# A fifth buffer for x and a new order of the mixer steps, in a MetaFormer block on one core of a Trainium2 chip

## The chip, the cores and the metric

The kernel runs on one core of a Trainium2 chip. The core has five engines with their own instruction queues: TensorE (PE, matrix products, with its weight loads shown as PEld), VectorE (DVE), ScalarE (ACT), GpSimd (POOL) and SyncE (SP, which here only issues DMAs). The metric is the device time of one execution in microseconds (us), as a median of several runs.

## The reference

The input x is 32 images of 16 x 16 tokens with 192 channels, in float32. A linear-attention block and a mixture of experts are applied, each with a residual:

```python
def _L0_conv_ref(x, ln_gamma, ln_beta, w_qkv, w_out, b_out, w_piece):
    ...
    xn = (x - mu) * jax.lax.rsqrt(var + LN_EPS) * ln_gamma + ln_beta
    qkv = xn @ w_qkv
    q, k, v = jnp.split(qkv, 3, axis=-1)
    q = jax.nn.relu(q) + EPS_ATTN
    k = jax.nn.relu(k) + EPS_ATTN
    ...
    kv = jnp.einsum('bhnwd,bhnwe->bhnde', k, v)
    kv = jnp.einsum('ij,bhjde->bhide', w_piece, kv)
    out = jnp.einsum('bhnwd,bhnde->bhnwe', q, kv)
    out = out.transpose(0, 2, 3, 1, 4).reshape(B, N, W, H * D)
    return out @ w_out + b_out
...
    x = x + _L0_conv_ref(_ln_c(x), ...)
    t = _to_tokens(x)
    t = t + _L0_ffn_ref(_ln_t(t), ...)
```

The second function has one shared expert and eight routed ones with two active for each token; each expert is a gated layer, silu(x Wg) * (x Wu), followed by Wd.

## The kernel before

Matrix products are taken at float32 precision from two parts of each operand, a rounded high part and the low rest (`xh` and `xl`, `oh` and `ol`, `wa_h` and `wa_l`).

**Stage A, the mixer.** The first stage runs over steps s = -1 to 36, all written out. In step s each engine works on several batches (images) at once, in a fixed order given by a table of pairs (offset, stage): (0, project_kv) means that batch s is projected to k and v. A batch passes through about seven steps. PE's order in a step is: project_kv of batch s, transpose_o of s-2, project_q of s, rank_rows of s-5, route of s-4, mix_kv of s-1, transpose_x of s+1, apply_q of s-1 (first half of the channels), project_out of s-2, transpose_x2 of s-3, apply_q of s-1 (second half).

The stages that matter below are these:

- **x and its normalisation.** SP loads x into `xin`, one of four places; DVE takes `statistics` and `moments`; ACT takes the root (L1010, `std1`); DVE does `invert` and `normalise`, into `xn`; POOL repeats the last 64 columns of `xn` (`repeat_last`, copy at L378). PE transposes it into bank 0 (`transpose_x`, L1085 and L1086), ACT copies it out (`copy_xt`, L968) and makes the high part (`split_x_high`, L974), and DVE the low part (`split_x_low`, L706).
- **Bank 0 is shared.** It also takes the transposes of the attention output (`transpose_o`, L1159), read by ACT (`oh`, L998) and DVE (`split_o`, `ol`, L744), and those of the second normalisation (`transpose_x2`, L1167 and L1168), read by ACT (`x2t`, L1035 and L1036). So `transpose_x` waits for `ol_ok` of batch s-2.
- **The scalings.** The weights over the 16 pieces go into v: `vx` holds 16 scaled copies of `vs`, one instruction for each. POOL makes 6 (L588) and ACT 10 (L978). `vx` has one place, so the scalings of batch s start when mix_kv of batch s-1 is done (`mix_ok[1]`), and mix_kv of batch s waits for all of them.
- **mix_kv** (L1119) is 24 matmuls, in two halves h of 12; DVE's `own_heads` (L733) turns each half into `kvbd` for apply_q.
- **The second half of a batch.** `residual` (L752) adds x; `statistics2`, `moments2`, ACT's root `std2` (L1042), `invert2` and `normalise2` follow; then `route`, and on DVE `add_bias`, `largest`, `experts`, `one_hot` (tile `hot`, L810); POOL counts (`count_rows`, L385 to L394) and scatters the row numbers with four indirect DMAs (L578).
- **Expert weights** arrive in steps 0 to 31, one of four parts in each step (part = s modulo 4). ACT makes the high part (L991); the low part (`split_low`, L374) is made by POOL for parts 0, 1 and 3 and by DVE, after `residual`, for part 2.

The order on DVE and ACT is written out in `step_a` of each engine. Every wait is a semaphore count, `reach(engine, semaphore, value)`; `s.n(k)` is the number of batches that lie before batch s+k.

**Stage B, the experts**, goes over 200 tiles of 128 rows: gathered rows are transposed, go through one expert, and are scattered; the last 64 tiles are those of the shared expert and join everything. Its code stays as it was but for where two small index tables and one view of `xin` lie.

Of the kernel before, what the change touches and what calls it, by code (L numbers as in the profile page):

```python
# [37 lines left out]
ZERO_RUN, ZERO_PARTS = 40, 5  # L38
FILL = TABLE // (P * ZERO_RUN)
# [4 lines left out]
VX_POOL = 6  # L44
# [3 lines left out]
class Step:  # L48
# [20 lines left out]
    def slot(self, k, ring):  # L69
        return (self.u + k) % ring  # L70

    def dma(self, k, ring):

        return self.linear(16 * U // ring, 16 * ((self.u + k) // ring) + 16)
# [35 lines left out]
def metaformer(nc, x, gamma, beta, w_qkv, w_out, b_out, piece_t, wg_s, wu_s, wd_s, wg_r, wu_r, wd_r,  # L110
# [3 lines left out]
    with ExitStack() as ctx:  # L114
# [46 lines left out]
        xin = sb("xin", [P, 4, J * C])  # L161
# [13 lines left out]
        kvbd = sb("kvbd", [HALF, 2, PIECES, HALF])  # L175
# [22 lines left out]
        fill = sb("fill", [P, FILL * ENTRY], I32)  # L198
# [3 lines left out]
        cnt_i = sb("cnt_i", [P, E], I32)  # L202
        need_i = sb("need_i", [P, E], I32)
        need = sb("need", [P, E])
# [6 lines left out]
        fill_i = fill[:, :]  # L211
        zero_u = fill[:, :].bitcast(U32)
# [32 lines left out]
        resg = xin[:, :, 0:C]  # L245
        hh = oh[:, :, :].rearrange("p h t -> p (h t)")[:, 0:FC * P]
        hl = ol[:, :, :].rearrange("p h t -> p (h t)")[:, 0:FC * P]
        tile_ids = sb("tile_ids", [P, 4], U32)
        tile_dest = sb("tile_dest", [P, 4], U32)
# [27 lines left out]
        x_in = sems("x_in", 4)  # L277
# [125 lines left out]
        def _(sp):  # L403
# [41 lines left out]
            def step_a(s):  # L445
# [15 lines left out]
                if s.number() is not None and 0 <= s.number() < ZERO_PARTS:  # L461
                    if s.number() == 0:
                        sp.wait_ge(zero_made, 1)
                    runs = slice(s.number() * ZERO_RUN // ZERO_PARTS, (s.number() + 1) * ZERO_RUN // ZERO_PARTS)
                    sp.dma_start(table.rearrange("(p n q) o -> p n (q o)", p=P, n=ZERO_RUN)[:, runs, :],
                                 zero_u.unsqueeze(1).to_broadcast([P, ZERO_RUN // ZERO_PARTS, zero_run])).then_inc(table_zero, 16)
# [63 lines left out]
        def _(pool):  # L530
# [60 lines left out]
            def repeat_last(rows, ready, done, s, k):  # L591

                reach_alone(pool, pool_passed, (ready, s.n(k + 1)))
                copy_on(pool, rows[:, :, C:CX], rows[:, :, P:C]).then_inc(done, 1)
# [44 lines left out]
        def _(dve):  # L639
# [34 lines left out]
            def statistics(s, k):  # L674
                slot = s.slot(k, 4)
                reach(dve, x_in[slot], s.dma(k, 4))
# [17 lines left out]
            def normalise(s, k):  # L694
                slot, m = s.slot(k, 4), s.slot(k, 2)
# [52 lines left out]
            def residual(s, k):  # L748
# [3 lines left out]
                dve.tensor_tensor(res[:, :], xin[:, s.slot(k, 4), :], proj_ps, ALU.add).then_inc(res_ok, 1)  # L752
# [86 lines left out]
            def step_a(s):  # L839
# [3 lines left out]
                for k, stage in ((-3, moments2), (-3, invert2), (-3, normalise2), (-5, store_gap),  # L843
                                 (1, statistics), (-2, split_o),
                                 (1, moments), (0, q_map), (1, invert), (-4, add_bias), (-5, add_region), (1, normalise),
                                 (-4, largest), (-5, own_ranks), (-1, lambda s, k: own_heads(s, k, 0)), (-4, experts),
                                 (-5, sum_places), (0, k_map), (-1, lambda s, k: own_heads(s, k, 1)),
                                 (1, split_x_low), (-4, one_hot),
# [6 lines left out]
                    if stage is residual and parts(s, 0) and s.slot(0, U) == 2:  # L855
# [100 lines left out]
        def _(act):  # L956
# [18 lines left out]

            def scale_v(s, first, last):
# [15 lines left out]

            def step_a(s):
                if batches(s, -2):
# [12 lines left out]
                if batches(s, 1):  # L1007
                    reach(act, mv_ok, s.n(1 + 1))
                    reach(act, rstd_ok, s.n(1))
                    act.activation(std1[:, :], mv[:, s.slot(1, 2), :, 1], ACT.Sqrt, scale=1.0 + EPS_LN, bias=eps[:, 0:1]).then_inc(std_ok, 1)  # L1010
                if parts(s, 0):
                    split_part(s, 0)
                for part in shared_parts(s, act):
                    split_part(part, 0)
                if batches(s, 0):
# [4 lines left out]
                    scale_v(s, VX_POOL, VX_POOL + 1)  # L1020
                if batches(s, 1):
                    copy_xt(s, 1)
                    split_x_high(s, 1)
                if batches(s, 0):
                    scale_v(s, VX_POOL + 1, PIECES - 3)
                if batches(s, -1):
                    reach(act, orow_ok, s.n(-1 + 1))
                    reach(act, xt_ps_ok, at_most(s.n(1 + 1), BATCH))
                    attended = orow_ps.rearrange("p (j c) -> p j c", j=J)
                    act.activation(o_rows[:, :, 0:C], attended, ACT.Copy)  # L1030
                    act.activation(o_rows[:, :, C:CX], attended[:, :, P:C], ACT.Copy).then_inc(orow_copied, 1)
                if batches(s, -3):
                    reach(act, x2_ps_ok, s.n(-3 + 1))
# [272 lines left out]
```

## Time and profile before

| | us |
|---|---|
| median of 3 runs | 1167.34 (1167.33 to 1167.49) |
| the profiled execution | 1169.01 |
| span of its profile | 1167.2 |
| PE busy in the span | 1049.5 (90%) |
| DVE busy | 833.6 (71%) |
| POOL busy | 611.3 (52%) |
| ACT busy | 573.8 (49%) |

The busy shares are averages over both stages. The first mixer product (L1119) starts at 33.39 us and the last at 435.52; the first transpose of stage B starts at 483.81. The granted clock of TensorE is full but for the first 50 us and the passage between the stages. Start-to-start distances between rows of one engine are used below as what an instruction costs its engine, since successive instructions overlap by some hundredths of a us.

### The profile page before, as it was taken

Reading aid. Unit: us, or ns where it says so; the run is one execution under the profiler, and the core shown is the slowest. Engines: PE = TensorE matmul, PEld = TensorE weight load, DVE = VectorE, ACT = ScalarE, POOL = GpSimd, SP = SyncE. Lnnn points to the kernel's source line nnn. Section 1 sums busy time; section 2 is a strip of 40 time slices with the busy share of each in tenths; the row PEclk is TensorE's granted clock in tenths of the full one; section 3 lists DMA queues with packets and bytes.
Section 4 is the critical chain, followed back from the end, with each engine's and each line's share of the span. In section 5 each row is a group of like instructions: output and inputs, shape, how many; then the busy total and the mean of one; then the engine's idle time right before and its main releaser. Section 6 shows DMA issues by size and latency. Waiting matters only on the chain.

```text
span 1167.2 us, 31379 instructions
## 1 busy us (share of the span) xinstructions
PE 1049.5 (90%) x8681; PEld 911.0 (78%) x8682; DVE 833.6 (71%) x2261; ACT 573.8 (49%) x1378; POOL 611.3 (52%) x904
## 2 busy tenths in 40 slices
PE   2999999999999985399999999999999999999997
PEld 2666665666666653399999999899999999999997
DVE  4688788888888778255555555555555568888888
ACT  2777776777767763133333333333333333433332
POOL 3358888888888876455555555555555530000000
PEclk9999999999999996699999999999999999999999
DMA  2442222222322222122222222222222225555554
GB/s 56 134 134 73 80 84 71 66 72 79 88 63 73 76 68 74 39 65 69 65 67 68 67 68 67 68 67 68 63 67 68 67 67 172 168 166 165 163 166 126
DMA packets 144165, 102.85 MB, mean 88 GB/s; under 512 B 62226, under 2 KB 137300, under 8 KB 144084
## 3 DMA queue, kind: packets, MB, share of 16 engines
q1 hardware_dynamic: 126932, 69.56, 22.0%
q0 software_dynamic: 17152, 32.27, 9.0%
q8 instruction: 43, 0.70, 0.2%
q14 instruction: 38, 0.31, 0.1%
HBM read 62.11 MB, written 39.65 MB: 87 GB/s over the span
## 4 chain that ended last, share of the span: by engine, by line
PE 55%; issue 3%; DMA 1%; DVE 0%; POOL 0%; ACT 0%; SPq 0%; POOLq 0%; DVEq 0%
PE bank L1076 31%; PE bank L1244 15%; PE bank L1255 6%; PE bank L1222 4%; DMA y_rows<-vx,tile_dest 1%; DMA vx<-xn_rows,tile_ids 0%; DMA vx<-xn_rows 0%; POOL table L578 0%; DVE ol L911 0%; ACT oh L1055 0%; DVE vx L936 0%; DVE vx L951 0%; DVE vx L924 0%; DVE vx L946 0%; DVE xl L915 0%
## 5 line engine op out<-in xcount | busy, mean ns | idle before, releaser
L1055 ACT ACTIVATE oh<-bank 128x384 fp32r<-128x384 f32 x200 | 98.2, 491 | 320.0 <-PE bank L1255 318.3
L626 POOL DMA_INDIRECT y_rows<-vx,tile_dest x136 | 133.7, 983 | 169.1 <-DMA y_rows<-vx,tile_dest 108.5
L978 ACT ACTIVATE vx<-vs,piece 128x384 f32<-128x384 f32 x320 | 175.0, 606 | 76.1 <-PE bank L1119 76.1
L931 DVE TENSOR_TENSOR vx<-vx,bank 128x384 f32<-128x384 f32 x200 | 110.8, 554 | 139.4 <-ACT vx L1064 119.2
L1244 PE MATMUL bank<-wd,oh 128*128 (+1 forms) x600 | 175.7, 347 | 2.4 <-DVE ol L911 2.3
L1076 PE MATMUL bank<-wa_h,xh 128*128 (+1 forms) x400 | 153.8, 384 | 26.0 <-issue 26.0
L578 POOL DMA_INDIRECT table<-ids,place x128 | 127.1, 993 | 56.3 <-issue 31.1
L619 POOL DMA_INDIRECT vx<-xn_rows,tile_ids x133 | 128.0, 963 | 48.2 <-issue 38.1
L1064 ACT ACTIVATE vx<-bank 128x384 f32<-128x384 f32 x200 | 98.3, 492 | 99.7 <-PE bank L1076 99.7
L911 DVE TENSOR_TENSOR ol<-bank,oh 128x384 fp32r<-128x384 f32 x200 | 111.5, 557 | 42.7 <-ACT oh L1055 40.0
L946 DVE TENSOR_REDUCE vx<-bank 128x192 f32<-128x384 f32 x200 | 111.4, 557 | 38.7 <-PE bank L1244 38.7
L588 POOL TENSOR_SCALAR vx<-vs,piece 128x384 f32<-128x384 f32 x192 | 128.4, 686 | 15.4 <-PE bank L1119 15.4
L1076 PE MATMUL bank<-wa_h,xl 128*128 (+1 forms) x400 | 136.1, 340 | 0.0
L1076 PE MATMUL bank<-wa_l,xh 128*128 (+1 forms) x400 | 135.9, 340 | 0.0
L1076 PE MATMUL bank<-wb,xl 128*128 (+1 forms) x400 | 135.8, 339 | 0.0
L1076 PE MATMUL bank<-wb,xh 128*128 (+1 forms) x400 | 135.6, 339 | 0.0
L1119 PE MATMUL bank<-vx,ks 128*32 128x512 f32 x768 | 118.0, 603 | 0.0
L733 DVE TENSOR_TENSOR kvbd<-bank,own_head 96x1536 f32<-96x1536 f32 x64 | 111.4, 1740 | 3.6 <-PE bank L1119 3.6
L1076 PEld LDWEIGHTS bank<-wa_h,xh 128*128 128x128 f32 x400 | 76.0, 190 | 33.7 <-issue 33.7
L1244 PEld LDWEIGHTS bank<-wd,oh 128*128 128x128 f32 x600 | 98.3, 191 | 3.2 <-DVE ol L911 3.2
L1222 PE MATMUL bank<-ident,vx 128*128 128x128 f32 x400 | 77.3, 275 | 24.4 <-DMA vx<-xn_rows,tile_ids 22.2
L1255 PE MATMUL bank<-ident,vx 128*128 128x128 f32 x600 | 97.9, 272 | 0.0
(192 smaller groups left out, 2275.1 us busy)
## 6 DMA issues: line engine op xcount, KB each, us to landing
vx<-y_rows SPq DMA_DIRECT2D x64, 192.0 KB, 2.5
vx<-xn_rows SPq DMA_DIRECT2D x64, 128.0 KB, 2.2
xin<-in_x_dram SPq DMA_DIRECT2D x32, 192.0 KB, 2.5
res_rows<-res SPq DMA_DIRECT2D x32, 192.0 KB, 2.7
xn_rows<-xn SPq DMA_DIRECT2D x32, 192.0 KB
xin<-res_rows SPq DMA_DIRECT2D x64, 96.0 KB, 2.1
out_dram<-vx SPq DMA_DIRECT2D x64, 96.0 KB, 1.7
table<-fill SPq DMA_DIRECT2D x5, 832.0 KB, 5.0
```

The costliest lines, as they stand in the source:

```text
L578: pool.indirect_dma_start(table, bass.IndirectOffsetOnAxis(ap=place[:, slot, m:m + 1], axis=0), ids[:, slot, j, c, :].bitcast(U32), None). ...
L588: ins = pool.tensor_scalar(vx[:, :, i, :], vs[:, :, :], piece[:, i:i + 1], 1.0, ALU.mult, ALU.mult)
L619: pool.indirect_dma_start(xg[:, slot, :], None, xn2_rows, bass.IndirectOffsetOnAxis(ap=tile_ids[:, slot:slot + 1], axis=0)).then_inc(xg_in ...
L626: pool.indirect_dma_start(y_rows, bass.IndirectOffsetOnAxis(ap=tile_dest[:, slot:slot + 1], axis=0), yo[:, slot, :], None).then_inc(y_put[ ...
L733: dve.tensor_tensor(kvbd[:, h, :, :].rearrange("p i (g c) -> p i g c", c=PAIR), mix_ps[h][0:HALF, :].rearrange("p (i c) -> p i c", c=PAIR) ...
L911: dve.tensor_tensor(hl[:, :], h_ps[:, 0:FC * P], hh[:, :].bitcast(F32), ALU.subtract).then_inc(b_hl, 1)
L978: ins = act.activation(vx[:, :, i, :], vs[:, :, :], ACT.Copy, scale=piece[:, i:i + 1])
L1076: ins = pe.matmul(out, left, right, start=n == 0, stop=n == len(terms) - 1)
L1119: ins = pe.matmul(mix_ps[h][g * PAIR:(g + 1) * PAIR, :], ks[:, j, c], vx[:, j, :, c], start=j == 0, stop=j == J - 1, tile_position=(0, g * ...
L1222: ins = pe.transpose(bank[0][:, h * P:(h + 1) * P], xg[:, slot, h * P:(h + 1) * P], ident[:, :])
L1244: ins = pe.matmul(y[:, 0:parts * C], left[:, f * P:(f + 1) * P], wd[:, one, f, 0:parts, :].rearrange("p o n c -> p (o n c)"), start=n == 0 ...
L1255: ins = pe.transpose(h_ps[:, r], hid[:, slot, r], ident[:, :])
```

## The change

- `xin` gets five places instead of four. SP loads batch s+3 in step s (and s+2 and s+3 in step -1); it waits for the residual of batch s-2 as before, so the load comes one step earlier relative to its use.
- Room for it is made by putting a constant table, `fill`, into the 32 unused partitions of `kvbd`, and some small index tables into other tiles. The five DMAs that write `fill` to memory in steps 0 to 4 now read 32 partitions with 32 runs each, not 128 with 8.
- POOL makes 5 scalings (`VX_POOL`), ACT 11. POOL no longer repeats the columns of `xn`; ACT does. The low part of weight part 3 goes from POOL to DVE.
- PE's order becomes: project_kv, transpose_o, project_q, route, first half of mix_kv, transpose_x, rank_rows, second half of mix_kv, apply_q (first half), project_out, transpose_x2, apply_q (second half).
- DVE's and ACT's orders change; the core of the diff, without the bookkeeping of semaphores and places:

```diff
-VX_POOL = 6
+VX_POOL = 5
...
-        xin = sb("xin", [P, 4, J * C])
+        xin = sb("xin", [P, 5, J * C])
...
-                if batches(s, 2):
-
-                    reach(sp, res_ok, s.n(2 - 4 + 1))
-                    sp.dma_start(xin[:, s.slot(2, 4), :].rearrange("p (j c) -> p j c", j=J),
-                                 batch_rows(x_rows, s, 2)).then_inc(x_in[s.slot(2, 4)], 16)
+                for k in (2, 3) if s.number() == -1 else (3,):
+                    if batches(s, k):
+                        slot = s.slot(k, 5)
+                        reach(sp, res_ok, s.n(k - 5 + 1))
+                        sp.dma_start(xin[:, slot, :].rearrange("p (j c) -> p j c", j=J),
+                                     batch_rows(x_rows, s, k)).then_inc(x_in[slot], 16)
...
             def step_a(s):
-                if batches(s, 1):
-                    repeat_last(xn, xn_ok, xn_twice, s, 1)
                 if batches(s, 0):
                     scale_v(s, 0)
-                if parts(s, 0) and s.slot(0, U) != 2:
+                if parts(s, 0) and s.slot(0, U) < 2:
                     split_low(pool, pool_passed, s, 0)
...
-                for k, stage in ((-3, moments2), (-3, invert2), (-3, normalise2), (-5, store_gap),
-                                 (1, statistics), (-2, split_o),
-                                 (1, moments), (0, q_map), (1, invert), (-4, add_bias), (-5, add_region), (1, normalise),
-                                 (-4, largest), (-5, own_ranks), (-1, lambda s, k: own_heads(s, k, 0)), (-4, experts),
-                                 (-5, sum_places), (0, k_map), (-1, lambda s, k: own_heads(s, k, 1)),
-                                 (1, split_x_low), (-4, one_hot),
+                for k, stage in ((-3, moments2), (1, statistics), (1, moments), (-3, invert2), (-3, normalise2), (-5, store_gap),
+                                 (1, invert), (1, normalise), (0, q_map), (-2, split_o), (-4, add_bias),
+                                 (-4, largest), (-1, lambda s, k: own_heads(s, k, 0)), (-5, add_region), (-4, experts),
+                                 (-5, own_ranks), (-5, sum_places), (-1, lambda s, k: own_heads(s, k, 1)),
+                                 (1, split_x_low), (0, k_map), (-4, one_hot),
                                  (-2, residual), (-2, statistics2)):
...
-                    if stage is residual and parts(s, 0) and s.slot(0, U) == 2:
+                    if stage is residual and parts(s, 0) and s.slot(0, U) >= 2:
...
-                for k, stage in ((0, project_kv), (-2, transpose_o), (0, project_q), (-5, rank_rows), (-4, route),
-                                 (-1, mix_kv), (1, transpose_x), (-1, lambda s, k: apply_q(s, k, 0)),
+                for k, stage in ((0, project_kv), (-2, transpose_o), (0, project_q), (-4, route),
+                                 (-1, lambda s, k: mix_kv(s, k, 0)), (1, transpose_x), (-5, rank_rows), (-1, lambda s, k: mix_kv(s, k, 1)),
+                                 (-1, lambda s, k: apply_q(s, k, 0)),
                                  (-2, project_out), (-3, transpose_x2), (-1, lambda s, k: apply_q(s, k, 1))):
```

ACT's `step_a` is now: `spread1` of batch s+1 (the root for its normalisation), the copies `oh` and `vs`, the repeated columns of `xn`, the high part of the weights, `copy_xt` and `split_x_high`, five scalings, `copy_x2t`, `copy_attended`, two scalings, `std2`, four scalings.

Three places in the order of the instructions follow. First DVE, from k_map and the second own_heads of a step on, before: `ks` is k_map, `kvbd` own_heads, `xl` split_x_low, `hot` one_hot, `res` residual, and `bn<-res` and `mv` are statistics2 and moments2.

```order
L725 TENSOR_SCALAR ks<-bank 128x192 x2
L733 TENSOR_TENSOR kvbd<-bank,own_head 96x1536
L706 TENSOR_TENSOR xl<-xt,xh 128x512
L810 TENSOR_TENSOR hot<-iota_e,top_i 128x32
L752 TENSOR_TENSOR res<-xin,bank 128x384
L758 BN_STATS bn<-res 128x6 x2
L764 BN_AGGR mv<-bn 128x2 x2
```

And now, in a step with weight part 3, where `bn<-xin` and the second `mv` are statistics and moments of batch s+1:

```order
L727 TENSOR_TENSOR kvbd<-bank,own_head 96x1536
L700 TENSOR_TENSOR xl<-xt,xh 128x512
L719 TENSOR_SCALAR ks<-bank 128x192 x2
L804 TENSOR_TENSOR hot<-iota_e,top_i 128x32
L746 TENSOR_TENSOR res<-xin,bank 128x384
L374 TENSOR_TENSOR wd<-raw,wd 128x3x192
L752 BN_STATS bn<-res 128x6 x2
L758 BN_AGGR mv<-bn 128x2 x2
L673 BN_STATS bn<-xin 128x6 x2
L680 BN_AGGR mv<-bn 128x2 x2
```

`ks` has moved from ahead of the second `kvbd` to behind `xl`, the subtraction for `wd` has come in behind `res`, and the statistics of x stand right behind moments2.

The second place is DVE at the turn of two steps, before: `rstd<-std` is invert, `xn<-xin` normalise, `qs` q_map, `ol` split_o, `logit` add_bias, `top` largest.

```order
L804 TENSOR_TENSOR second<-top 128x2
L679 BN_STATS bn<-xin 128x6 x2
L744 TENSOR_TENSOR ol<-bank,oh 128x256
L744 TENSOR_TENSOR ol<-bank,oh 64x256
L686 BN_AGGR mv<-bn 128x2 x2
L715 TENSOR_SCALAR qs<-bank 96x2x16x8 x2
L692 RECIPROCAL rstd<-std 128x2
L785 TENSOR_TENSOR logit<-bank,bias_e 128x16
L820 TENSOR_TENSOR rank<-bank,region_e 128x16
L700 TENSOR_SCALAR xn<-xin,mv,rstd 128x192 x2
L791 MAX top<-logit 128x8 x2
```

And now:

```order
L798 TENSOR_TENSOR second<-top 128x2
L686 RECIPROCAL rstd<-std 128x2
L694 TENSOR_SCALAR xn<-xin,mv,rstd 128x192 x2
L709 TENSOR_SCALAR qs<-bank 96x2x16x8 x2
L738 TENSOR_TENSOR ol<-bank,oh 128x256
L738 TENSOR_TENSOR ol<-bank,oh 64x256
L779 TENSOR_TENSOR logit<-bank,bias_e 128x16
L785 MAX top<-logit 128x8 x2
L727 TENSOR_TENSOR kvbd<-bank,own_head 96x1536
```

`xn<-xin` stood behind `ol` and `qs`, and now stands ahead of both; the rank rows have moved behind the first `kvbd`.

The third place is ACT, from its first scaling (`vx<-vs,piece`) of a step on, before; `xt<-bank,gb` is copy_xt, `xh` split_x_high, `xn<-bank` copy_attended, `xt<-bank` copy_x2t, `std` std2.

```order
L978 ACTIVATE vx<-vs,piece 128x2x192
L968 ACTIVATE xt<-bank,gb 128x256 x2
L974 ACTIVATE xh<-xt 128x512
L978 ACTIVATE vx<-vs,piece 128x2x192 x6
L1030 ACTIVATE xn<-bank 128x2x192
L1031 ACTIVATE xn<-bank 128x2x64
L1035 ACTIVATE xt<-bank 128x256
L1036 ACTIVATE xt<-bank 64x256
L978 ACTIVATE vx<-vs,piece 128x2x192
L1042 ACTIVATE std<-mv,eps 128x2
L978 ACTIVATE vx<-vs,piece 128x2x192 x2
L998 ACTIVATE oh<-bank 128x256 x2
```

And now, where the second `std` is std1 and `xn<-xn` the repeated columns:

```order
L977 ACTIVATE vx<-vs,piece 128x2x192 x5
L1002 ACTIVATE xt<-bank 128x256
L1003 ACTIVATE xt<-bank 64x256
L996 ACTIVATE xn<-bank 128x2x192
L997 ACTIVATE xn<-bank 128x2x64
L977 ACTIVATE vx<-vs,piece 128x2x192 x2
L1046 ACTIVATE std<-mv,eps 128x2
L977 ACTIVATE vx<-vs,piece 128x2x192 x4
L973 ACTIVATE std<-mv,eps 128x2
L1012 ACTIVATE oh<-bank 128x256 x2
L1019 ACTIVATE vs<-bank 128x192 x2
L1023 ACTIVATE xn<-xn 128x2x64
```

No scaling stands ahead of copy_xt any more, x2t goes ahead of the attended rows, four scalings instead of two follow std2, and std1 comes right behind them, ahead of `oh` and `vs`.

## Rows read from the trace of the kernel before

**Rows 1.** Windows: us, busy us of each engine (x instructions), PEclk, DMA share, GB/s

```profile
56.08:424.43 368.35, 341.95 (x3919) 237.30 (x3918) 311.08 (x1028) 276.15 (x677) 290.67 (x533) 1.00 0.28 81
```

**Rows 2.** Timeline of PE: start, length, instruction (all us) [idle before <- releaser]

```profile
24.85 0.33 PE L1085 MATMUL bank<-ident,xn 128*128 128x128 f32 x1 [2.00 <-POOL xn L378]
...
213.63 3.63 PE L1119 MATMUL bank<-vx,ks 128*32 128x512 f32 x24
...
217.20 0.33 PE L1085 MATMUL bank<-ident,xn 128*128 128x128 f32 x1
...
217.78 0.87 PE L1147 MATMUL bank<-kvbd,qs 96*32 96x96 f32 x32
...
221.11 0.44 PE L1076 MATMUL bank<-qa_h,xh 128*128 128x384 f32 x1
...
223.83 0.63 PE L1159 MATMUL bank<-ident,xn 128*128 128x128 f32 x4 [0.69 <-ACT xt L1036]
...
226.51 3.63 PE L1119 MATMUL bank<-vx,ks 128*32 128x512 f32 x24
```

**Rows 3.** Waits of the 28 steps: us in total, times, longest

```profile
ACT vx L978 <- PE bank L1119: 67.4, 28, 2.7
...
PE bank L1085 <- POOL xn L378: 7.3, 13, 0.8
```

**Rows 4.** Timelines of POOL and DVE around one_hot, and POOL's first scaling of another step

```profile
180.86 1.12 POOL L588 TENSOR_SCALAR vx<-vs,piece 128x384 f32<-128x384 f32 x1
...
181.46 1.55 DVE L810 TENSOR_TENSOR hot<-iota_e,top_i 128x32 f32<-128x32 f32 x1
...
181.96 0.99 POOL L374 TENSOR_TENSOR wa_l<-raw,wa_h 128x384 fp32r<-128x384 f32 x1
...
217.46 0.59 POOL L588 TENSOR_SCALAR vx<-vs,piece 128x384 f32<-128x384 f32 x1 [0.86 <-PE bank L1119]
```

**Rows 5.** Timeline of ACT in the step of rows 2

```profile
217.38 0.61 ACT L978 ACTIVATE vx<-vs,piece 128x384 f32<-128x384 f32 x1 [2.50 <-PE bank L1119]
...
219.49 3.14 ACT L978 ACTIVATE vx<-vs,piece 128x384 f32<-128x384 f32 x6
...
224.09 0.29 ACT L1042 ACTIVATE std<-mv,eps 128x2 f32<-128x2 f32 x1
...
224.27 1.12 ACT L978 ACTIVATE vx<-vs,piece 128x384 f32<-128x384 f32 x2
```

**Rows 6.** Timeline of DVE in the step of rows 2 and the next

```profile
217.69 0.60 DVE L725 TENSOR_SCALAR ks<-bank 128x192 f32<-128x192 f32 x2
...
218.22 1.74 DVE L733 TENSOR_TENSOR kvbd<-bank,own_head 96x1536 f32<-96x1536 f32 x1
...
219.88 0.67 DVE L706 TENSOR_TENSOR xl<-xt,xh 128x512 fp32r<-128x512 f32 x1
...
220.48 0.17 DVE L810 TENSOR_TENSOR hot<-iota_e,top_i 128x32 f32<-128x32 f32 x1
...
220.59 0.54 DVE L752 TENSOR_TENSOR res<-xin,bank 128x384 f32<-128x384 f32 x1
...
221.81 0.25 DVE L764 BATCH_NORM_AGGREGATE mv<-bn 128x2 f32<-128x6 f32 x2
...
225.96 0.75 DVE L744 TENSOR_TENSOR ol<-bank,oh 128x256 fp32r<-128x256 f32 x2
...
226.78 0.71 DVE L715 TENSOR_SCALAR qs<-bank 96x256 f32<-96x256 f32 x2
...
227.42 0.14 DVE L692 RECIPROCAL rstd<-std 128x2 f32<-128x2 f32 x1
...
227.65 0.65 DVE L700 TENSOR_SCALAR xn<-xin,mv,rstd 128x192 f32<-128x192 f32 x2
```

**Rows 7.** Line 374, the low parts of the weights: xcount, ns min/median/max, first and last start

```profile
L374 DVE TENSOR_TENSOR wb<-raw,wb x8: 954/956/1328, 52.2 to 419.4; 64x768 fp32r<-64x768 f32 x8
...
L374 DVE TENSOR_TENSOR wd<-vx,wd x1: 759/759/759, 457.6 to 457.6; 128x576 fp32r<-128x576 f32 x1
```

More of the change, by code:

```diff
@@ L37 @@
 ENTRY = 16
-ZERO_RUN, ZERO_PARTS = 40, 5
-FILL = TABLE // (P * ZERO_RUN)
+FILL_ROWS, ZERO_RUN, ZERO_PARTS = 32, 160, 5
+FILL = TABLE // (FILL_ROWS * ZERO_RUN)
 TILES = TOKENS // P
@@ L69, in slot @@
     def slot(self, k, ring):
-        return (self.u + k) % ring
+        return (self.number() + k if isinstance(self.it, int) else self.u + k) % ring
     def dma(self, k, ring):
+        if isinstance(self.it, int):
+            return 16 * ((self.number() + k) // ring) + 16
         return self.linear(16 * U // ring, 16 * ((self.u + k) // ring) + 16)
@@ L197, in metaformer @@
         place_f = sb("place_f", [P, 2, J * 2])
-        fill = sb("fill", [P, FILL * ENTRY], I32)
         second = sb("second", [P, BATCH, J])
-        cnt_i = sb("cnt_i", [P, E], I32)
-        need_i = sb("need_i", [P, E], I32)
-        need = sb("need", [P, E])
+        cnt_i, need_i = (hot[:, 0, 0, n, :].bitcast(I32) for n in range(2))
+        need = hot[:, 1, 0, 0, :]
         ends = sb("ends", [1, 3, E])
@@ L275, in metaformer @@
         table_zero = sem("table_zero")
[L277 removed]
+        x_in = sems("x_in", 5)
         bn_ok, mv_ok, std_ok, rstd_ok, xn_ok, xn_twice = map(
@@ L974, in split_x_high, with spread1 @@
                 act.activation(xh[:, :, :], xt[:, :, :], ACT.Copy).then_inc(xh_ok, 1)
+            def spread1(s, k):
+                reach(act, mv_ok, s.n(k + 1))
+                reach(act, rstd_ok, s.n(k))
+                act.activation(std1[:, :], mv[:, s.slot(k, 2), :, 1], ACT.Sqrt, scale=1.0 + EPS_LN, bias=eps[:, 0:1]).then_inc(std_ok, 1)
             def scale_v(s, first, last):
@@ L991, in split_part, with copy_attended, copy_x2t @@
                 act.activation(high, src, ACT.Copy).then_inc(high_ok, 1)
+            def copy_attended(s, k):
+                reach(act, orow_ok, s.n(k + 1))
+                reach(act, xt_ps_ok, at_most(s.n(k + 2 + 1), BATCH))
+                attended = orow_ps.rearrange("p (j c) -> p j c", j=J)
+                act.activation(o_rows[:, :, 0:C], attended, ACT.Copy)
+                act.activation(o_rows[:, :, C:CX], attended[:, :, P:C], ACT.Copy).then_inc(orow_copied, 1)
+            def copy_x2t(s, k):
+                reach(act, x2_ps_ok, s.n(k + 1))
+                reach(act, xl_ok, at_most(s.n(k + 4 + 1), BATCH))
+                act.activation(x2t[:, 0, :], xt_ps[:, 0, :], ACT.Copy)
+                act.activation(x2t[0:CB, 1, :], xt_ps[0:CB, 1, :], ACT.Copy).then_inc(x2t_ok, 1)
             def step_a(s):
+                if batches(s, 1):
+                    spread1(s, 1)
                 if batches(s, -2):
@@ L1007, in step_a @@
                 if batches(s, 1):
-                    reach(act, mv_ok, s.n(1 + 1))
-                    reach(act, rstd_ok, s.n(1))
-                    act.activation(std1[:, :], mv[:, s.slot(1, 2), :, 1], ACT.Sqrt, scale=1.0 + EPS_LN, bias=eps[:, 0:1]).then_inc(std_ok, 1)
+                    reach(act, xn_ok, s.n(1 + 1))
+                    act.activation(xn[:, :, C:CX], xn[:, :, P:C], ACT.Copy).then_inc(xn_twice, 1)
                 if parts(s, 0):
@@ L1014, in step_a @@
                     split_part(part, 0)
+                if batches(s, 1):
+                    copy_xt(s, 1)
+                    split_x_high(s, 1)
                 if batches(s, 0):
@@ L1019, in step_a @@
                         act.wait_ge(dve_made, DVE_CONSTANTS)
[L1020 to L1023, printed above, removed]
-                if batches(s, 0):
[L1025 to L1033, printed above, removed]
-                    reach(act, xl_ok, at_most(s.n(1 + 1), BATCH))
-                    act.activation(x2t[:, 0, :], xt_ps[:, 0, :], ACT.Copy)
-                    act.activation(x2t[0:CB, 1, :], xt_ps[0:CB, 1, :], ACT.Copy).then_inc(x2t_ok, 1)
-                if batches(s, 0):
-                    scale_v(s, PIECES - 3, PIECES - 2)
+                    scale_v(s, VX_POOL, VX_POOL + 5)
+                if batches(s, -3):
+                    copy_x2t(s, -3)
+                if batches(s, -1):
+                    copy_attended(s, -1)
+                if batches(s, 0):
+                    scale_v(s, VX_POOL + 5, VX_POOL + 7)
                 if batches(s, -2):
```

50 lines of the change are left out of this document (23 added, 27 removed).

## The prediction

> **What bounds the kernel now.** I read the stretches first. Between the third mixer product and the thirty-first, TensorE is busy for 342 of 368 us at full clock, so this part of stage A is near TensorE's own work but not at it [rows 1]. It holds 28 steps, 368.35 / 28 = 13.155 us each. Stage B and the passage to it keep their code and count as unchanged, within 2 us.
>
> Then one step on PE, start to start [rows 2]: 12.88 us from mixer to mixer, with 0.69 us lost ahead of transpose_o, which waits for x2t on ACT. Without that wait a step is 12.19 us of matmuls. The mean step is 0.28 longer than this one; the waits over the stretch tell why: 7.3 us, 0.26 a step, are lost at transpose_x in 13 of the steps, to the repeated columns that POOL makes behind its scatter [rows 3]. So the prize is at most 28 x 0.96 = 27 us. ACT is not the bound by its work: it waits 67.4 us, 2.4 us a step, for the mixer to free `vx` [rows 3]; it is late because x2t stands behind seven scalings.
>
> **The change, part by part.** Both waits go. x2t now stands behind five scalings, and copy_xt has been done while the second half of the mixer runs. The repeated columns are made by ACT, under 0.3 us where the step still left it 2.4 us, and POOL loses them, one scaling of 0.6 us [rows 4] and the subtraction for `wd`, so it is earlier everywhere. The eleventh scaling costs ACT 0.52 us (six took 3.14) [rows 5], also from the 2.4 us.
>
> The fifth place costs nothing and gives nothing by itself: the load waits for the same residual as before, and what it allows is that statistics and moments stand ahead of std2's answer. Without it, they would wait for the load behind moments2, but the root std1 is asked for only after ACT's last scaling, later still; that covers both cases. The load has the same place in SP's queue and the same wait, so nothing behind it moves. The table writes from 32 partitions are read by nobody before the scatter of step 5; if they took twice as long, the cover would still be four steps.
>
> What the change adds is a longer **ring** through DVE and ACT that did not bind before. Before, std1 was asked for early in the step, and std2 had two scalings behind it. Now transpose_x stands between the halves of the mixer, and it needs bank 0 empty, so it waits for split_o; split_o stands behind q_map and normalise; normalise needs std1; std1 stands behind four scalings, these behind std2, and std2 behind residual and statistics2 of the same step. Residual stands behind split_x_low, k_map, one_hot and the second own_heads, which needs the second half of the mixer. One turn is one step:
>
> - residual to std2: 1.22 to moments2 and 0.25 for it, 1.47 (220.59 to 221.81, and the length of that row) [rows 6];
> - std2 to std1: 0.18 + 4 x 0.52 = 2.26 [rows 5];
> - std1 0.29 (as std2), the reciprocal 0.14 with a hand-over, 0.20 in all, normalise 0.65 less 0.07 of overlap, q_map 0.64, split_o 0.75, the hand-over to PE 0.1: 2.56 [rows 5, 6];
> - the transposes 0.58, rank_rows some 0.06, half a mixer 3.57 / 2 = 1.79: 2.43 [rows 2];
> - to the second own_heads 0.18, and 1.66 for it: 1.84 [rows 2, 5, 6];
> - split_x_low 0.60, k_map 0.53, one_hot 0.11: 1.24 [rows 6].
>
> The sum is 11.80 us. In two of four steps the subtraction for weights now stands on DVE between residual and statistics2: 0.95 for `wb` as before, 0.76 for `wd`, each with 0.04 behind it [rows 7], (0.99 + 0.80) / 4 = 0.45 on average. That is 12.25 us, already a little over PE's 12.19. Ahead of the change nothing hung on this: DVE had slack there, since std2 was asked for late.
>
> **A hold to be added.** One_hot is a tiny instruction that can be held by POOL. In one of four steps it took 1.55 instead of 0.11: it began while POOL's last scaling was running, which had itself been drawn out from 0.59 to 1.12 by split_x_low, and ended only when POOL's next instruction, the subtraction for `wa_l`, was done [rows 4]. Between one_hot and split_x_low there is now k_map, so POOL takes up its scalings again. From the mixer's end: POOL's five scalings start at 0.26 (217.20 to 217.46) and take 4 x 0.59 less some overlap, 2.3, and 1.12 for the one that split_x_low draws out, ending at 3.68; one_hot is ready at 0.18 + 1.66 + 0.60 + 0.53 = 2.97. If it slips in as the fourth scaling ends, at 3.1, the hold is near nothing; if it waits for the fifth, 0.7. I take 0.35, between the two, since the row of 1.55 speaks for a hold and the fourth scaling's end falls on the very time that one_hot is ready. A step is then **12.25 + 0.35 = 12.60 us**.
>
> The Trainium skill, SBUF — State Buffer, section Who interferes with whom, states that a VectorE instruction with two SBUF inputs and a GpSimd instruction that reads SBUF exclude each other, the first to issue holding the ports for its whole length. By that rule a hold is at most the one instruction that runs, and the step 12.25 to 12.95; the row of 1.55 outlasted two of POOL's, so the trace agrees on the lock and not on its end.
>
> **The sum.** 28 x (13.155 - 12.60) = 15.5 us. At the start, transpose_x of the second batch waited 2.00 us for std1 behind ACT's copies [rows 2]; the root now comes first, so I take 2.0 us (0 to 4, as that step's later waits go too or stay). The end of stage A is POOL's scatters in series, unchanged within 2 us. In all 17.5 us. The profiled execution took 1169.0 us (span 1167.2 and 1.8 around it), which gives 1151.5; the median of the runs lies 1.7 lower, so **1150 us**.
>
> **Rivals.**
>
> - *Nothing is held.* The ring turns in 12.25: 28 x 0.905 + 2 = 27.3, 1140 us. For it: the fourth scaling ends just in time, and in the step shown before one_hot followed split_x_low unheld (220.48 to 220.59) [rows 6]. Against it: the row of 1.55, and k_map now in between.
> - *One_hot is held to the end of the fifth scaling every time.* 12.95 a step: 5.7 + 2 = 7.7, 1160 us. For it: the row of 1.55; against it, the unheld one of the rows.
> - *Slower: the hold outlasts POOL's subtraction too.* In the two of four steps with `wa_l` on POOL, which follows the fifth scaling at once, one_hot waits for it as it did in the row of 1.55, another 0.99: 12.95 + 0.50 = 13.45 a step, 8.3 us slower, less 2.0: 1174 us. It decides once the holds are over 0.98 us a step on average. The row speaks for it; against it, that POOL is earlier now and one_hot may come in ahead.
> - *k_map late.* It stands behind split_x_low, and PE's project_kv needs it. Own_heads, split_x_low and k_map end 0.18 + 1.66 + 0.60 + 0.60 = 3.04 after the mixer; PE's work between (before, 3.91 from 217.20 to project_kv at 221.11 [rows 2], 0.58 of it the transposes that have moved) takes 3.33. A margin of 0.3: this costs only where split_x_low is held, and falls within the cases above.
>
> **How the numbers follow.** Forecast 0.40, nothing held 0.24, held once 0.18, slower 0.14, others on either side 0.04. The range takes in the first three with the 2 us of the start and of the end: 1138 to 1164. A run tells 0.2%, 2.3 us, from no change: faster 0.78, the same 0.08, slower 0.14.
>
> **What would show it.** Right: no wait of transpose_o for x2t, none of transpose_x for POOL; instead transpose_x waiting for `ol` by some tenths, and the mixer for ACT's last scaling, most of all in steps with `wb` and `wd`; mixers 12.6 apart on average. Wrong: one_hot rows of 1.5 us in steps with `wa_l` (the slower case), project_kv waiting for `ks`, or a step under 12.2, which would mean that PE's matmuls cost less than I read. If the transposes of the second batch still wait 2 us at the start, the term of the start is wrong.

## The result, and the profile after

The changed kernel takes **1150.44 us** (median of 4 runs, 1150.20 to 1150.96) against 1167.41 for the kernel before on the same chip: a ratio of 0.9848, 95% interval 0.9835 to 0.9860. The predicted time was 1150. The profiled execution took 1150.96 us, with a span of 1149.1, 18.1 less than before. That the time was met is luck: the ring came out too short because one of its branches was left out, the weights and the hold came out too dear, and these errors cancel; what was held was another instruction than the one named, and two sentences on the parts of the change were wrong.

Where the 18.1 us come from, by the starts of mixers and of stage B: 0.8 up to the third mixer (55.26, before 56.08), 16.0 over the next 28 steps, 0.45 between there and the first transpose of stage B (466.53, before 483.81), and 0.8 in stage B.

The stretch of these 28 steps after, as windows (columns as in [rows 1]):

```profile
55.26:407.60 352.34, 334.03 (x3916) 243.53 (x3917) 313.65 (x1031) 299.93 (x729) 270.78 (x469) 1.00 0.30 84
```

352.34 / 28 = 12.584 us a step, before 13.155 [rows 1]. PE in one step after, start to start of two mixers (beside [rows 2]), and at the end DVE's split_o of that step:

```profile
167.15 1.92 PE L1121 MATMUL bank<-vx,ks 128*32 128x512 f32 x12
...
169.51 0.30 PE L1089 MATMUL bank<-ident,xn 128*128 128x128 f32 x1 [0.44 <-issue]
...
170.10 1.92 PE L1121 MATMUL bank<-vx,ks 128*32 128x512 f32 x12
...
177.00 0.60 PE L1161 MATMUL bank<-ident,xn 128*128 128x128 f32 x4
...
179.49 1.92 PE L1121 MATMUL bank<-vx,ks 128*32 128x512 f32 x12
...
168.67 0.74 DVE L738 TENSOR_TENSOR ol<-bank,oh 128x256 fp32r<-128x256 f32 x2
```

Transpose_o at 177.00 no longer waits; transpose_x, between the halves of the mixer, waits 0.44 us. The row names no releaser, but split_o ends at 169.41, 0.10 us ahead of it, as the ring has it. The waits of 60 to 415 us (beside [rows 3]; us in total, times, longest):

```profile
DVE rstd L686 <- ACT std L973: 29.2, 27, 1.3
...
ACT vx L977 <- PE bank L1121: 9.8, 27, 2.6
...
PE bank L1089 <- issue: 9.5, 26, 0.6
...
ACT std L1046 <- DVE mv L758: 5.0, 6, 0.9
...
PE bank L1121 <- ACT vx L977: 4.3, 7, 0.7
PE bank L1080 <- DVE ks L719: 3.9, 2, 2.6
```

The wait for POOL's columns is gone, and ACT's wait for the mixer has shrunk from 67.4 to 9.8 us. DVE waits for std1 in nearly every step, 1 us each time. The mixer waits for ACT's last scaling 7 times, in the steps with `wb`. The last line is two waits for `ks` only: two steps are long, 13.97 us (from the mixer at 191.69) and 14.86 (from 230.48); the others are mostly 12.92 with `wb` and 12.2 to 12.4 without.

The longer of the two, in DVE's and POOL's timelines, with PE's wait:

```profile
235.98 2.83 POOL L589 TENSOR_SCALAR vx<-vs,piece 128x384 f32<-128x384 f32 x5
236.91 3.41 DVE L700 TENSOR_TENSOR xl<-xt,xh 128x512 fp32r<-128x512 f32 x1
238.79 0.98 POOL L374 TENSOR_TENSOR wa_l<-raw,wa_h 128x384 fp32r<-128x384 f32 x1
240.25 0.61 DVE L719 TENSOR_SCALAR ks<-bank 128x192 f32<-128x192 f32 x2
241.00 0.42 PE L1080 MATMUL bank<-qa_h,xh 128*128 128x384 f32 x1 [2.63 <-DVE ks L719]
```

Here split_x_low, not one_hot, is held: 3.41 us instead of 0.68, until POOL is through with its five scalings and the subtraction behind them. In the step shown before:

```profile
172.30 3.72 POOL L589 TENSOR_SCALAR vx<-vs,piece 128x384 f32<-128x384 f32 x5
173.75 0.68 DVE L700 TENSOR_TENSOR xl<-xt,xh 128x512 fp32r<-128x512 f32 x1
```

There split_x_low comes in and POOL is drawn out, from 2.83 to 3.72. One_hot was held in no step (line 804: 172 to 509 ns, median 196).

### The profile page after: what moved, and what is told of

Read it like the earlier page. It is cut to its first block, busy times and chain, and to the rows that moved or that the text cites. A ratio compares the mean times of both kernels' runs of the same rounds, so it can differ in the third digit from the quotient of the medians.

```text
span 1149.1 us, 31441 instructions
## 1 busy us (share of the span) xinstructions
PE 1039.7 (90%) x8681; PEld 916.4 (80%) x8682; DVE 839.0 (73%) x2269; ACT 602.4 (52%) x1442; POOL 588.4 (51%) x832
## 4 chain that ended last, share of the span: by engine, by line
PE 56%; issue 3%; DMA 1%; DVE 0%; POOL 0%; ACT 0%; SPq 0%; POOLq 0%; DVEq 0%
PE bank L1080 31%; PE bank L1248 15%; PE bank L1259 6%; PE bank L1226 4%; DMA y_rows<-vx,hot_rank 0%; DMA vx<-xn_rows,hot_rank 0%; DMA vx<-xn_rows 0%; POOL table L579 0%; DVE ol L904 0%; ACT oh L1059 0%; DVE vx L929 0%; DVE vx L944 0%; DVE vx L917 0%; DVE vx L939 0%; DVE xl L908 0%
## 5 line engine op out<-in xcount | busy, mean ns | idle before, releaser
L620 POOL DMA_INDIRECT y_rows<-vx,hot_rank x136 | 133.7, 983 | 169.4 <-DMA y_rows<-vx,hot_rank 108.3
L977 ACT ACTIVATE vx<-vs,piece 128x384 f32<-128x384 f32 x352 | 188.0, 606 | 10.3 <-PE bank L1121 10.3
L589 POOL TENSOR_SCALAR vx<-vs,piece 128x384 f32<-128x384 f32 x160 | 124.4, 790 | 63.7 <-PE bank L1121 48.4
L613 POOL DMA_INDIRECT vx<-xn_rows,hot_rank x133 | 128.0, 962 | 47.5 <-issue 38.7
L1121 PE MATMUL bank<-vx,ks 128*32 128x512 f32 x768 | 124.3, 604 | 8.7 <-ACT vx L977 8.7
```

Source lines behind the costliest of these rows:

```text
L589: ins = pool.tensor_scalar(vx[:, :, i, :], vs[:, :, :], piece[:, i:i + 1], 1.0, ALU.mult, ALU.mult)
L613: pool.indirect_dma_start(xg[:, slot, :], None, xn2_rows, bass.IndirectOffsetOnAxis(ap=tile_ids[:, slot:slot + 1], axis=0)).then_inc(xg_in ...
L620: pool.indirect_dma_start(y_rows, bass.IndirectOffsetOnAxis(ap=tile_dest[:, slot:slot + 1], axis=0), yo[:, slot, :], None).then_inc(y_put[ ...
L977: ins = act.activation(vx[:, :, i, :], vs[:, :, :], ACT.Copy, scale=piece[:, i:i + 1])
L1121: ins = pe.matmul(mix_ps[h][g * PAIR:(g + 1) * PAIR, :], ks[:, j, c], vx[:, j, :, c], start=j == 0, stop=j == J - 1, tile_position=(0, g * ...
```

## The experiments

Each ran beside the kernel before on the same chip, so ratios to it are compared; the changed kernel's is 0.9848. A step is the mean of the 28 from the third mixer on, in one profiled execution; for "four places, statistics late" and "std1 and split_x_low early" that execution is the slowest of its kernel (1157.91 and 1145.20 us).

| kernel | us | ratio, 95% interval | step, us |
|---|---|---|---|
| before with five places alone | 1168.74 | 1.0005 (0.9996 to 1.0014) | 13.16 |
| changed, four places | 1164.64 | 0.9976 (0.9962 to 0.9990) | 12.97 |
| changed, four places, statistics late | 1155.08 | 0.9882 (0.9867 to 0.9897) | 12.77 |
| changed, POOL 6 scalings, ACT 10 | 1181.22 | 1.0109 (1.0093 to 1.0126) | 13.49 |
| changed, `wa_l` almost left out | 1152.25 | 0.9858 (0.9839 to 0.9877) | 12.47 |
| changed, split_x_low early | 1150.21 | 0.9840 (0.9827 to 0.9853) | 12.57 |
| changed, subtractions moved | 1142.44 | 0.9776 (0.9763 to 0.9789) | 12.38 |
| changed, std1 early | 1161.56 | 0.9929 (0.9900 to 0.9957) | 12.82 |
| std1 and split_x_low early | 1141.98 | 0.9768 (0.9751 to 0.9785) | 12.18 |
| the same, subtractions moved | 1143.52 | 0.9780 (0.9768 to 0.9793) | 12.23 |
| the same, subtractions further back | 1136.81 | 0.9734 (0.9721 to 0.9748) | 12.07 |
| the same, both roots a scaling later | **1136.30** | 0.9725 (0.9712 to 0.9739) | 12.06 |

### The fifth place

The changed kernel with four places:

```diff
-        xin = sb("xin", [P, 5, J * C])
+        xin = sb("xin", [P, 4, J * C])
...
-                for k in (2, 3) if s.number() == -1 else (3,):
+                for k in (2,):
```

> The changed kernel with four places for x instead of five; its orders and the 11 to 5 split stay. Mine (the fifth place gives nothing by itself): the load of x is asked for by the same residual as before, about 1.5 us ahead of the statistics that need it, so DVE waits 1 to 2 us there, but it now waits about 1 us for std1 later in the step anyway. 1148 to 1155 us, steps of the 28 longer by 0 to 0.15. Rival (statistics set the ring once they wait for the load): the wait is added in full, about 1 us in each of 28 steps, 1170 us or more, no better than before.

It loses 15 us by the ratios, more than I expected and less than the rival. Its waits have a line that no kernel with five places has (us, times, longest):

```profile
DVE bn L673 <- DMA xin<-in_x_dram: 38.3, 27, 2.9
```

1.4 us a step for the load, where DVE's slack is 1 us and normalise2 stands behind it. The second kernel also puts the statistics where x has landed:

```diff
-((-3, moments2), (1, statistics), (1, moments), (-3, invert2), (-3, normalise2), (-5, store_gap),
+((-3, moments2), (-3, invert2), (-3, normalise2), (-5, store_gap), (1, statistics), (1, moments),
```

> The changed kernel with four places for x, and statistics and moments behind store_gap, where x has landed. Mine (the fifth place buys the place of the statistics ahead of std2's answer and nothing else): DVE no longer waits for the load, std1 is asked for some 0.3 us later than in the changed kernel, and the mean step is 12.6 to 12.9: 1151 to 1158 us, 7 to 13 us under the kernel with four places and the statistics early. Rival (with four places the load is late there too): 1162 us or more. Rival (the place of the statistics is free): 1150 us.

As expected in time: 12.77 us a step, 11 us under the first one by the ratios and 4 over the changed kernel. But DVE still waits for the load, 5.2 us in 7 waits, most of it in two long steps (15.98 and 13.76). The third is the kernel before with the five places and smaller tables alone, nothing else of the diff:

> The kernel before with the five places for x and the smaller tables alone; orders, split of the scalings and repeated columns as before. Mine (the fifth place has worth only where statistics stand ahead of std2's answer): no difference, 1165 to 1169 us. Rival (the earlier load is worth something in the old order too): 1160 us or less. Rival (the table writes from 32 partitions, or the loads that come earlier, disturb other transfers): 1171 us or more.

No difference. The fifth place is worth nothing in the old order; in the new one the kernel with four places is within 3 us of before, unless the statistics move too.

### The hold of split_x_low and POOL's cycle

```diff
-VX_POOL = 5
+VX_POOL = 6
...
-                    scale_v(s, VX_POOL, VX_POOL + 5)
+                    scale_v(s, VX_POOL, VX_POOL + 4)
```

> The changed kernel with POOL making 6 scalings and ACT 10, as before the change; the orders stay. Mine (POOL's lateness is what brings the hold of split_x_low): POOL's own cycle in steps with wa_l grows from some 12.3 to 12.9 us, POOL is late in most of them and split_x_low is held to the end of its scalings: rows of 2 to 4.5 us in 7 to 14 steps, 1160 to 1180 us. Rival (POOL has 3 us of slack ahead of the mixer and the hold is chance): 1148 to 1152 us, still two steps of 14 us.

1181 us, slower than before and 1 us over the range: six of the 28 steps, each the first of two with `wa_l`, take 17.2 to 17.3 us, and split_x_low takes 4.04 to 4.10 in them. I had expected 7 to 14 held steps. One of them, timelines of POOL, DVE and PE:

```profile
178.76 3.39 POOL L589 TENSOR_SCALAR vx<-vs,piece 128x384 f32<-128x384 f32 x6
179.61 4.05 DVE L700 TENSOR_TENSOR xl<-xt,xh 128x512 fp32r<-128x512 f32 x1
182.13 0.98 POOL L374 TENSOR_TENSOR wa_l<-raw,wa_h 128x384 fp32r<-128x384 f32 x1
184.34 0.41 PE L1080 MATMUL bank<-qa_h,xh 128*128 128x384 f32 x1 [3.27 <-DVE ks L719]
```

POOL is late there, but not from a step with `wa_l`: in the step before, with `wd`, its six scalings took 5.56 us (from 165.71). It starts its scalings 0.80 to 0.86 us ahead of split_x_low in the held steps, and 1.53 ahead where it is on time. In the seven steps with `wb` POOL is late too (0.55 to 1.09 us ahead), and split_x_low is held in none.

The other way round, with POOL's cycle made shorter (the low part of the gate and up weights is left out but for 8 of 384 columns):

```diff
+            if part < 2:
+                high, low, src = (a[:, 0:8] for a in (high, low, src))
             eng.tensor_tensor(low, src, high.bitcast(F32), ALU.subtract).then_inc(split_ok, 1)
```

> The changed kernel with POOL's subtraction for wa_l done for 8 of its 384 columns; the low parts of the other columns of the gate and up weights are left out (filled with zeros at the start by DVE, which may move all of stage A by up to 8 us). Mine (the two long steps come from POOL being late after two steps with wa_l): POOL's cycle falls by 0.9 us in these steps, it starts its scalings on time in all of them, split_x_low is never held, and the steps of 13.97 and 14.86 become 12.2 to 12.9; the mean of the 28 falls from 12.58 to 12.45. Rival (the two steps are long for another reason, the late raw weights): both stay.

Both long steps are gone; no step is over 13.1 us. The total does not fall, since the first mixer comes 3.7 us later. That the zeros alone do this is not shown: in variants without them the first mixer comes up to 2.4 us later as well. All of split_x_low's rows (xcount, ns min/median/max, first and last start):

```profile
L703 DVE TENSOR_TENSOR xl<-xt,xh x28: 675/678/742, 65.5 to 401.7; 128x512 fp32r<-128x512 f32 x28
```

So without a late POOL there is no hold; but a late POOL does not always bring one. In the changed kernel POOL starts its scalings 0.93 to 1.36 us ahead of split_x_low in twelve of the 28 steps, and two are held, so that two is the count of one execution. POOL has no slack in the changed kernel: in a step with `wa_l` its own cycle, from the first scatter to the next first one (167.39 to 179.67), is 12.28 us, and two such steps follow one another. The rival edit takes split_x_low out of the scalings' way:

```diff
-(-1, lambda s, k: own_heads(s, k, 1)), (1, split_x_low), (0, k_map)
+(1, split_x_low), (-1, lambda s, k: own_heads(s, k, 1)), (0, k_map)
```

> The changed kernel with split_x_low on DVE ahead of the second own_heads instead of behind it, so that it runs before POOL's scalings, not in them. Mine (the two steps of 13.97 and 14.86 us are split_x_low held by POOL, rows of 2.05 and 3.41 us): those rows fall to 0.7, both steps to 12.2 to 12.9, in all 4 us less, and apply_q's second half may wait 0.1 us a step: 1145 to 1150 us. Rival A (POOL's lateness itself makes the steps long): the two steps stay at 14 us. Rival B (own_heads, later by 0.6 us, holds PE at apply_q): 28 x 0.3 to 0.5 us more, 1155 to 1162 us.

A half miss in the steps. The step of 14.86 becomes 12.42, but the other stays at 13.77: there ACT waits 2.02 us for the weights of `wb` ahead of copy_xt, so split_x_low has to wait for `xh`. And own_heads, 0.6 later, makes apply_q's second half wait 0.15 and ACT's attended copy 0.18 in a step shown by the trace, and most steps take 12.4 to 12.7. Gain and loss cancel.

### The subtractions in the ring

```diff
+                    if stage is moments2 and parts(s, -1) and s.slot(-1, U) >= 2:
+                        split_low(dve, dve_passed, s, -1)
...
-                    if stage is residual and parts(s, 0) and s.slot(0, U) >= 2:
-
-                        split_low(dve, dve_passed, s, 0)
```

> The changed kernel with DVE's subtractions for wb and wd moved from between residual and statistics2 to behind moments2 of the next step, where DVE later waits 1 us for std1. Mine (they stand in the ring, the term of 0.45 us a step): std2 is asked for 1 us sooner in these steps, the steps that follow wb fall from 12.9 to 12.3 and those that follow wd to 12.2: 5 us less in the 28, 1144 to 1148 us. Rival (the raw weights are freed 0.9 us later, and ACT's wait for them, 1.5 us once, becomes 1 to 2 us in each step with wb or wa_h, ahead of copy_xt): 1150 to 1160 us. Rival (DVE's normalise2 is later and std1's answer no longer waits): no change.

Better than expected, though not as I had split it. Of four steps that follow one another (mixers 9 to 13, counted from 0), the one with `wb` falls from 12.92 to 12.15 us, the one with `wd` hardly, from 12.36 to 12.32, the two with `wa_l` from 12.34 and 12.20 to 12.25 and 12.22. That is 0.20 us a step on the mean of the 28, 5.7 us, and 1.3 more in the second step of all, which falls from 12.55 to 11.25. ACT's wait for std2's moments, 5.0 us in the changed kernel, is gone. The two long steps are still there (13.46 and 14.88).

### The ring through std1

```diff
                 if batches(s, 0):
-                    scale_v(s, VX_POOL + 7, PIECES)
+                    scale_v(s, VX_POOL + 7, VX_POOL + 8)
+                if batches(s, 2):
+                    spread1(s, 2)
+                if batches(s, 0):
+                    scale_v(s, VX_POOL + 8, PIECES)
```

> The changed kernel with the root std1 of the next rows asked for on ACT behind one scaling after std2, ahead of the last three scalings. Mine (the ring through std1 sets the step): in the profile of the changed kernel DVE waits 0.9 to 1.3 us for std1 in each step and PE 0.24 to 0.56 at transpose_x for split_o; both go, and a step falls from a mean of 12.58 towards PE's own 11.9 to 12.1: 1134 to 1142 us. Rival A (POOL): in the steps that make wa_l POOL's own cycle is already some 12.3 us, so with shorter steps it falls behind, its scalings run when split_x_low comes, and the steps of 14 to 15 us, two of 28 now, become four to seven: 1142 to 1152 us. Rival B (the mixer's wait for ACT's last scaling sets the step): no change, 1150 us, as ACT has the same work ahead of the mixer.

Mine and rival A at once, and A by more than I gave it. DVE's wait for std1 and PE's at transpose_x go, and steps without a hold take 11.86 to 12.2 (with `wb` 12.8 to 13.1). But POOL falls behind, split_x_low is held in 6 of 28 steps, and steps of up to 16.94 us eat the gain: 1161.56. The runs of this kernel spread from 1149.65 to 1167.97. The costliest hold (POOL, then DVE):

```profile
239.01 2.83 POOL L589 TENSOR_SCALAR vx<-vs,piece 128x384 f32<-128x384 f32 x5
...
239.11 4.24 DVE L700 TENSOR_TENSOR xl<-xt,xh 128x512 fp32r<-128x512 f32 x1
```

With both edits:

> The two edits together: std1 early and split_x_low ahead of the second own_heads. Mine: std1's gain, with no split_x_low held however late POOL is: 1130 to 1140 us, steps of 11.9 to 12.2 throughout but for those with wb. Rival (POOL's cycle of some 12.3 us in two of four steps, or ACT's eleven scalings, is the next bound): steps stay at 12.3, 1142 to 1146 us. Rival (own_heads later by 0.6 holds PE): no better than std1 early alone.

1141.98 us, 2 us over my range, with the steps as I had them: three of four are 12.02 to 12.08 us, in which PE idles 0.1 us at most, and split_x_low is 704 ns at most in the 28. What is left is the step with `wb`, 12.53, where ACT waits for std2's moments and the mixer for ACT. Three ways to mend it; first the place that had helped above:

> Std1 early, split_x_low ahead of the second own_heads, and the subtractions for wb and wd behind moments2. In the kernel with the first two, three of four steps are 12.02 to 12.08 us with no idle time on PE, and the step with wb is 12.53. Mine: that one falls to 12.1 too, 7 x 0.4 = 3 us less than with the two, 1137 to 1140 us. Rival (DVE has hardly any idle time left, so normalise and split_o are late by up to 0.95 us instead): the same as with the two, 1142 us, or up to 3 us more. Rival (raw weights late): 1145 us or more.

No gain, as the first rival had it: `wb` no longer holds std2 but now holds the moments for std1 (ACT waits 3.4 us for them, 6 times), and the step becomes 12.68. Then further back, behind these moments too (`if stage is moments and parts(s, -1) ...`):

> Std1 early, split_x_low ahead of the second own_heads, and the subtractions for wb and wd behind moments of the next rows, so that neither std2 nor std1 waits for them. Mine: no step over 12.2, 1137 to 1140 us. Rival (the raw weights are freed 1.8 us later than in the changed kernel, and ACT waits for their load by 1 to 2 us ahead of copy_xt in two of four steps): 1144 to 1152 us.

And without moving them, one scaling more ahead of each root:

```diff
-                    scale_v(s, VX_POOL + 5, VX_POOL + 7)
+                    scale_v(s, VX_POOL + 5, VX_POOL + 8)
```

> Std1 early and split_x_low ahead of the second own_heads, with both roots one scaling later on ACT (std2 with three scalings behind it, std1 with two). Mine: in the kernel with the first two edits, ACT waits 0.3 us for the moments in each step with wb, and PE 0.5 us for ACT's last scaling; with one scaling more ahead of std2 that wait goes and the step with wb falls from 12.53 to 12.1, the others stay at PE's 12.03: 7 x 0.4 = 3 us less, 1138 to 1140 us. Rival (the roots, 0.5 us later, hold split_o and transpose_x again): steps of 12.2 to 12.3, 1143 to 1148 us.

Both do what was expected, and a little more: of the 28 steps, all but two are 11.9 to 12.05 us; in the other two, 12.2 to 12.7, ACT waits 1.1 to 1.5 us for the raw weights of `wb`. The second is the best kernel of the study, 1136.3 us, 1.2% under the changed kernel by the ratios (0.9725 against 0.9848). In its steps PE is the bound; the windows of its 28:

```profile
55.12:392.69 337.57, 334.18 (x3916) 243.44 (x3917) 309.02 (x1028) 297.26 (x729) 255.81 (x469) 1.00 0.31 88
```

PE is busy for all but 3.4 of 337.57 us, where the changed kernel has 18.3 idle in 352.34.

## Why the prediction came out, step by step

**The two waits go, and a ring takes their place.** Right. The transposes that wait and DVE's wait for std1 are as named, and std1 early removes both.

**The ring is 11.80 us without weights.** Too short: 12.15 to 12.33 us in the ordinary steps of the kernel with the subtractions moved, 12.23 on average over four. The step that failed is the path from the mixer to std2: I summed the branch over residual and statistics2 on DVE and left out what stands ahead of std2 on ACT. ACT and the last line DVE of the turn shown above:

```profile
172.13 2.65 ACT L977 ACTIVATE vx<-vs,piece 128x384 f32<-128x384 f32 x5 [0.28 <-PE bank L1121]
...
176.23 0.25 DVE L758 BATCH_NORM_AGGREGATE mv<-bn 128x2 f32<-128x6 f32 x2
...
176.83 0.29 ACT L1046 ACTIVATE std<-mv,eps 128x2 f32<-128x2 f32 x1
...
179.04 0.28 ACT L973 ACTIVATE std<-mv,eps 128x2 f32<-128x2 f32 x1
```

From the mixer's second half on, ACT works without a break from 172.13 to std1 at 179.04. DVE has std2's moments at 176.48, but ACT gets to std2 at 176.83. The ring closes through ACT, 0.35 us later than through the branch on DVE that I summed. In the kernel with the subtractions moved, too, std2 starts as soon as ACT gets to it in all 28 steps. The other terms fit: std1 at 166.91 to the transposes at 169.51 is 2.60 (2.56 predicted), std2 to std1 2.21 (2.26).

It is not the eleventh scaling that ACT is late by. The kernel in which POOL makes 6 and ACT 10 shows it in a step with `wa_l` in which nothing is held (from the mixer at 80.33):

```profile
87.85 0.39 ACT L1002 ACTIVATE xt<-bank 128x256 f32<-128x256 f32 x1 [0.25 <-DVE xl L700]
88.13 0.36 ACT L1003 ACTIVATE xt<-bank 64x256 f32<-64x256 f32 x1
88.60 0.49 ACT L996 ACTIVATE xn<-bank 128x384 f32<-128x384 f32 x1
...
90.16 0.29 ACT L1046 ACTIVATE std<-mv,eps 128x2 f32<-128x2 f32 x1
```

With one scaling less ACT waits, 0.25 us for split_x_low ahead of x2t and 0.11 (88.49 to 88.60) ahead of copy_attended (`xn<-bank`), for the second half of apply_q that it reads, and std2 starts 9.83 us behind the mixer's start, against 9.84 in the same step of the changed kernel; both steps take 12.50. So that scaling did come from idle time, as predicted, and so did the columns: they stand behind std1, and ACT still waits for the transposes ahead of copy_xt, 1.33 us in the step shown first. The branch left out goes over the second half of apply_q, copy_attended and the two scalings between it and std2. The kernel with split_x_low early agrees: it delays that second half by 0.15 us, and its steps with `wa_l` take 12.4 to 12.5 us instead of 12.2 to 12.3.

**The weights cost 0.45 us a step.** Mis-sized: 12.58 less 12.38 with them moved, 0.20. The branch through DVE has some 0.35 us to give before the ring feels it: `wd` costs next to nothing and `wb` 0.77, not 0.80 and 0.99. Part of that 0.77 is that `wb`'s own row takes 1.25 us in five of the seven steps, not the 0.95 that I read from [rows 7].

**One_hot is held, 0.35 us a step.** The step of the prediction that failed as a mechanism. It was held in no step. Split_x_low was, in two of 28, which is 0.13 us a step: 1.05 over a usual step with `wb` and 2.67 over one without, 3.72 / 28. What it cost is the rival "k_map late", which I had counted as costing only where split_x_low is held: PE's project_kv waited for `ks`, one of my signs of being wrong. I had reckoned that POOL is "earlier everywhere"; but in steps with `wa_l` its cycle of 12.28 us is as long as the step, and in steps with `wd` it gains nothing by giving up the subtraction: beside that subtraction on DVE its five scalings take 4.99 us (from 159.87), against 3.80 where it is moved. So POOL falls behind, and the kernel almost without `wa_l` shows that there is no hold where it does not. 12.23 + 0.20 + 0.13 is 12.56, against 12.60 predicted: a ring too short by 0.43, weights too dear by 0.25 and a hold too dear by 0.22.

**"The fifth place costs nothing and gives nothing by itself."** True as it stands, in the kernel before (1.0005). False in what I went on to say, that without it the statistics would wait for the load only behind moments2 and a later root "covers both cases": the load comes 1.4 us too late, more than DVE's 1 us, and 15 of the 17 us hang on the place, or 4 once the statistics are moved behind.

**The start, 2.0 us, and the end, none.** 0.8 and 1.3. The first mixer comes 3.26 us earlier (30.13, before 33.39), but the next two steps are 12.58 and 12.55 us, before 11.32 and 11.37: DVE waits 6.6 us for std1 in two waits there, so the ring seems to bind there too, where PE has less work. The wait of 2.00 us at the second transposes is gone, but I had its cause wrong: its row ends on POOL's copy, behind a normalise that stood behind q_map (22.89), when std1 had been done since 21.64.

**The rivals.** Nothing held (1140) was not the likeliest, and would not have been: without the two holds the kernel would be at about 1147. The slower rival, a hold that outlasts `wa_l`, exists: it is what POOL with 6 scalings does, on split_x_low, in six of 28 steps and at a higher price, 1181.

The Trainium skill, SBUF — State Buffer, section Who interferes with whom, says that a VectorE instruction with two SBUF inputs contends with a GpSimd instruction that reads SBUF, and that the order of issue decides who blocks. The trace agrees on the pair (`xl` against the scalings, in both directions); on the length it shows more than the one instruction that the prediction took from that rule: rows of 3.41, 4.05 and 4.24 us, each through five or six of POOL's instructions, the subtraction for `wa_l` the last. That it is the ports is the page's account; no run here varies them.

## What to carry to other kernels

An instruction that closes a ring waits for what it reads and for all that stands ahead of it on its own engine: follow every branch of the turn, through each engine's own order, and take the longest. Work added to an engine whose own cycle is already as long as the step shows up elsewhere, here, at times, as another engine's instruction that is held; so when one bound is lifted, compare every engine's cycle with the new step before counting the gain. A buffer that is worth nothing alone can be what an order stands on: undo it in the new order, not only in the old one.

## What had not been expected of the hardware

When split_x_low on DVE, which has two operands in SBUF, comes while POOL works through SBUF operands, it either gets in at once (30 of its 32 rows in the changed kernel are 0.68 to 0.81 us) or waits through several of POOL's successive instructions, up to six. In the changed kernel and its variants, from the third mixer on, it was never held where POOL had begun its scalings 1.4 us or more ahead; where POOL had begun 0.1 to 1.36 us ahead, some were held and some not (with POOL making 6 scalings, 0.82 us ahead: not held; 0.85: held 4.05 us). What decides it is not settled by these runs.
